# GpSimd reciprocal roots by a power and one Newton step, and the attention loop re-ordered, in a fused patch-embedding, attention and expert kernel

### Which function is being tuned?

```python
z = layernorm(layernorm(patches) @ W_proj + b_proj)        # 36 patches an image, 768 -> 256
h = concat([cls, z], 1) + pos_emb;  h = concat([h, txt], 1) # 1 + 36 + 77 tokens
x = layernorm(h)
c_kv = x @ W_dkv.T;  q = x @ W_dq.T @ W_uq.T               # 16 heads of 16 columns
attn = softmax(causal(q_lat @ c_kv.T / sqrt(hs)))
h = h + (attn @ c_kv) @ v_eff
x = layernorm(h)
weights = routing(x @ Wr / temperature)                    # 8 experts
h = h + sum_e weights_e * (silu(x @ Wg_e) * (x @ Wu_e)) @ Wd_e
```

### What was edited?

GpSimd's `scales` takes a power of the variance, with exponent -0.5, and one Newton step, where it took a seed and three steps; VectorE no longer makes the seed. The diff also re-orders the calls of every engine's attention loop: a pair's token transposes, latents, queries, keys and values are made up to one image earlier, queries and keys of pair p are drawn apart over two images, the third norm (`x2_*`) moves to images 7, 8, 11 and 13, the routing of the first chunk (`route(0)`, `logits_back(0)`, `distances`, `combined`) moves about one image earlier, and the copies of expert weights (`weights_high`, `weights_low`) go behind the exponentials and the scales. Ahead of the loop, memsets of the value tiles, the moments of patch tile 4, the token stores and the transfers of patch tile 5 and text change places, and pair 1 uses the bank `proj_b` for its token transposes.

```diff
             def scales(k):
                 ...
                 pool.wait_ge(seeds_ready, k + 1)
-                for _ in range(3):
-                    scaling.then(pool.tensor_tensor(t, yy, yy, ALU.mult))
-                    scaling.then(pool.tensor_tensor(t, t, v, ALU.mult))
-                    scaling.then(pool.tensor_scalar(t, t, -0.5, 1.5, ALU.mult, ALU.add))
-                    scaling.then(pool.tensor_tensor(yy, yy, t, ALU.mult))
+                scaling.then(pool.tensor_tensor(yy, v, power[0:w, 0:1].to_broadcast([w, at.stop - at.start]), ALU.pow))
+                scaling.then(pool.tensor_tensor(t, yy, yy, ALU.mult))
+                scaling.then(pool.tensor_tensor(t, t, v, ALU.mult))
+                scaling.then(pool.tensor_scalar(t, t, -0.5, 1.5, ALU.mult, ALU.add))
+                scaling.then(pool.tensor_tensor(yy, yy, t, ALU.mult))
                 pool.tensor_tensor(o[0:w, at], o[0:w, at], yy, ALU.mult).then_inc(scales_ready, 1)
...
             for n in range(NI):
-                if n in SPLITS:
-                    weights_low(SPLITS.index(n))
-                if n == 1:
+                if n == 0:
                     scales(3)
...
+                if n in SPLITS:
+                    weights_low(SPLITS.index(n))
                 pool.wait_ge(y_done, n + 1)
...
-                dve.tensor_scalar(r[0:w, at].bitcast(I32), newton[0:w, 0, at].bitcast(I32), -0.5, RSQRT_SEED,
-                                  ALU.mult, ALU.add).then_inc(seeds_ready, 1)
...
             # TensorE, ahead of the loop and in it
             scores(0)
+            tokens_transposed(1)
+            embed(5)
             maxima_transposed(0)
             scores(1)
+            latents(1)
             transposed_scores(0)
             maxima_transposed(1)
-            embed(5)
-            tokens_transposed(1)
-            latents(1)
             for s in range(4):
                 project_qk(1, s)
+            project_v(1)
+            tokens_transposed(2)
             for n in range(1, NI):
                 if n + 1 < NI:
                     scores(n + 1)
...
                 weighted(n - 1)
-                if n == 11:
-                    logits_back(0)
-                if n % 2 == 0:
-                    if g < G:
-                        project_qk(g, 0)
-                        project_qk(g, 1)
-                    if n in (6, 8, 10, 12):
-                        x2_transposed(n // 2 - 3)
+                if n % 2 == 1:
+                    p = (n + 3) // 2
+                    if p < G:
+                        latents(p)
+                    if n == 9:
+                        route(0)
                 else:
-                    if g < G:
-                        project_v(g)
-                    if g + 1 < G:
-                        tokens_transposed(g + 1)
+                    p = (n + 2) // 2
+                    if p < G:
+                        project_qk(p, 2)
+                        project_qk(p, 3)
+                        project_v(p)
+                    if n == 8:
+                        x2_transposed(1)
                 transposed_scores(n)
                 if n + 1 < NI:
                     maxima_transposed(n + 1)
                 weighted_transposed(n - 1)
-                if n % 2 == 0:
-                    if g < G:
-                        project_qk(g, 2)
-                        project_qk(g, 3)
+                if n % 2 == 1:
+                    p = (n + 3) // 2
+                    if p < G:
+                        project_qk(p, 0)
+                        project_qk(p, 1)
+                    if n in (7, 11, 13):
+                        x2_transposed((0, 2, 3)[(7, 11, 13).index(n)])
                 else:
-                    if g + 1 < G:
-                        latents(g + 1)
-                if n == 9:
-                    route(0)
-                if n == NI - 1:
-                    weights_back(0)
+                    p = (n + 4) // 2
+                    if p < G:
+                        tokens_transposed(p)
+                    if n == 10:
+                        logits_back(0)
+                    if n == 14:
+                        weights_back(0)
```

More of the change, by code:

```diff
@@ L137, in build @@
         temp = sb(ctx, "temp", [128, 2])
+        power = sb(ctx, "power", [128, 1])
         lgT = sb(ctx, "lgT", [NE, TC])
@@ L379, in two_tiles, with tokens_bank @@
             return ps[:, 0:2 * TG].rearrange("p (k t) -> p k t", k=2)
+        def tokens_bank(g):
+            return proj_b if g == 1 else trans
         def x2_cols(x, g):
@@ L463, in _ @@
             text(0)
-            for t in range(4, NTILE):
-                patches_in(t)
+            patches_in(4)
             sp.wait_ge(cls_made, 1)
             sp.dma_start(h[0:1, :, :], cls[0:1, 2:3, :].to_broadcast([1, NI, C])).then_inc(cls_put, 16)
-            text(1)
-            sp.dma_start(wr_raw[:, :, :], Wr.rearrange("(k p) n -> p k n", p=128)).then_inc(wr_in, 16)
-            sp.dma_start(temp[:, 0:1], temperature.partition_broadcast(128)).then_inc(wr_in, 16)
             def tokens_put(t):
@@ L482, in _ @@
             tokens_put(0)
+            patches_in(5)
+            text(1)
+            sp.dma_start(wr_raw[:, :, :], Wr.rearrange("(k p) n -> p k n", p=128)).then_inc(wr_in, 16)
+            sp.dma_start(temp[:, 0:1], temperature.partition_broadcast(128)).then_inc(wr_in, 16)
             stage_load(0)
@@ L559, in _ @@
             scaling = Steps(pool, pool_step)
+            scaling.then(pool.memset(power[:, :], -0.5))
             def scales(k):
@@ L607, in _ @@
             for n in range(NI):
-                if n in SPLITS:
-                    weights_low(SPLITS.index(n))
+                if n == 0:
+                    scales(3)
                 if n == 1:
-                    scales(3)
-                if n == 2:
                     embeddings(3)
                     embeddings(4)
+                if n == 2:
+                    scales(4)
                 if n == 3:
-                    scales(4)
-                if n == 4:
                     embeddings(5)
@@ L708, in high_x @@
                 after(act, cd_ps, g)
-                act.copy(xh[:, :, :], two_tiles(trans)).then_inc(xh_ready, 1)
+                act.copy(xh[:, :, :], two_tiles(tokens_bank(g))).then_inc(xh_ready, 1)
             def high_latents(g):
@@ L772, in weights_transposed @@
                 act.copy(wT[0:n, r, :], routing_bank(r)[0:n, 256:256 + T]).then_inc(wT_ready, 1)
+            patches_out(4)
             normalised(0)
@@ L776, in _ @@
             high_x(0)
-            patches_out(4)
             high_latents(0)
+            patches_out(5)
             qk_out(0, 0)
-            patches_out(5)
             qk_out(0, 2)
             values_out(0)
+            normalised(1)
+            embeddings_normalised(2)
+            high_x(1)
+            normalised(2)
+            high_latents(1)
+            exponentials(0)
+            qk_out(1, 0)
+            qk_out(1, 2)
+            values_out(1)
+            high_x(2)
             act.wait_ge(wr_in, 32)
@@ L785, in _ @@
             act.copy(wrh[:, :, 0:NE], wr_raw[:, :, :]).then_inc(wrh_ready, 1)
[L787 to L796, removed]
-                if n in (6, 8, 10, 12):
[L798 to L806, removed]
-                if n % 2 == 0:
-                    if g < G:
-                        qk_out(g, 0)
-                    if n == 2:
+            for n in range(1, NI):
+                if n == 8:
+                    x2_norm(1)
+                weighted_out(n - 1)
+                if n % 2 == 1:
+                    p = (n + 3) // 2
+                    if p < G:
+                        high_latents(p)
+                    if n in (7, 11):
+                        act.wait_ge(scales_ready, 6 if n == 7 else 8)
+                    if n in (7, 11, 13):
+                        x2_norm((0, 2, 3)[(7, 11, 13).index(n)])
+                    if n == 9:
+                        logits_out(0)
+                else:
+                    p = (n + 2) // 2
+                    if p < G:
+                        qk_out(p, 2)
+                        values_out(p)
+                    if n == 8:
+                        x2_high(1)
+                exponentials(n)
+                if n == NI - 1:
+                    weights_transposed(0)
+                if n % 2 == 1:
+                    p = (n + 3) // 2
+                    if p < G:
+                        qk_out(p, 0)
+                    if n in (7, 11, 13):
+                        x2_high((0, 2, 3)[(7, 11, 13).index(n)])
+                    if p + 1 < G:
+                        normalised(p + 1)
+                    if n == 1:
@@ L811, in _ @@
                         embeddings_normalised(3)
                         embeddings_normalised(4)
-                    if n == 4:
+                    if n == 3:
                         embeddings_normalised(5)
-                    if g + 1 < G:
-                        normalised(g + 1)
```

(139 more changed lines are left out.)

4 lines of the change are left out of this document (1 added, 3 removed).

### What does the profiler show before the change?

One profiled execution on the slowest core, in us unless ns is written; L12 is line 12 of the kernel. 1 busy time (PEld: TensorE's weight loads), 2 busy tenths in 40 slices (PEclk: granted clock), 3 DMA queues, 4 the chain that ended last, 5 costly groups with the idle time before them and its releaser, 6 DMA issues.

```text
span 473.6 us, 9983 instructions
## 1 busy us (share of the span) xinstructions
PE 421.0 (89%) x4029; PEld 369.9 (78%) x4029; DVE 250.9 (53%) x570; ACT 186.8 (39%) x326; POOL 151.7 (32%) x240
## 2 busy tenths in 40 slices
PE   3978679899797798879899999999999999999993
PEld 2857558688686687668799888999899999999992
DVE  2738626566665556644757732657434444353442
ACT  5322233465545545335386333732332323232230
POOL 4325100525163231213554322232332323222230
PEclk9998779899899999879999999999999999999998
DMA  7740000002021020202231020210203111021101
GB/s 203 199 128 9 11 2 3 11 12 72 1 69 34 38 68 3 69 2 63 86 84 43 20 43 24 77 37 24 42 22 79 21 39 38 24 67 33 41 1 39
DMA packets 12442, 22.27 MB, mean 47 GB/s; under 512 B 1939, under 2 KB 10559, under 8 KB 12268
## 3 DMA queue, kind: packets, MB, share of 16 engines
q1 hardware_dynamic: 12396, 21.63, 17.8%
HBM read 19.09 MB, written 1.93 MB: 44 GB/s over the span
## 4 chain that ended last, share of the span: by engine, by line
PE 69%; DVE 8%; issue 6%; ACT 5%; DMA 5%; POOL 4%; SPq 2%; POOLq 0%; DVEq 0%; ACTq 0%
PE ring L88 10%; PE ring L90 10%; PE ring L89 10%; PE ring L1418 5%; PE proj_a L88 4%; PE proj_a L89 4%; PE proj_a L90 4%; DMA raw<-in_attn_weights 3%; PE trans L88 3%; PE trans L90 3%; PE trans L89 3%; PE psY L1493 2%; DVE mx L1017 2%; PE psY L1339 1%; PE ring L1426 1%
## 5 line engine op out<-in xcount | busy, mean ns | idle before, releaser
L636 POOL TENSOR_TENSOR hf<-sg,wu 128x456 f32<-128x456 f32 x64 | 74.7, 1171 | 154.8 <-DVE wu L1226 113.7
L88 PE MATMUL ring<-x2h,expert_w_hi 128*128 128x456 f32 x256 | 94.5, 369 | 2.1 <-DVE wu L1226 2.1
L90 PE MATMUL ring<-x2l,expert_w_hi 128*128 128x456 f32 x256 | 94.6, 369 | 0.0
L89 PE MATMUL ring<-x2h,expert_w_lo 128*128 128x456 f32 x256 | 94.5, 369 | 0.0
L1226 DVE TENSOR_TENSOR wu<-ring,wb 128x456 f32<-128x456 f32 x64 | 40.1, 632 | 86.0 <-PE ring L90 72.1
L843 ACT ACTIVATE sg<-ring 128x456 f32<-128x456 f32 x64 | 35.4, 553 | 108.6 <-PE ring L90 108.3
L1233 DVE TENSOR_TENSOR hl<-hf,hh 128x456 fp32r<-128x456 f32 x64 | 53.2, 839 | 22.9 <-ACT hh L850 21.4
L88 PEld LDWEIGHTS ring<-x2h,expert_w_hi 128*128 128x128 f32 x256 | 48.0, 188 | 7.6 <-issue 2.5
L89 PEld LDWEIGHTS ring<-x2h,expert_w_lo 128*128 128x128 f32 x256 | 48.1, 188 | 5.0
L90 PEld LDWEIGHTS ring<-x2l,expert_w_hi 128*128 128x128 f32 x256 | 48.0, 187 | 4.8
L850 ACT CAST hh<-hf 128x456 fp32r<-128x456 f32 x64 | 36.2, 572 | 36.1 <-POOL hf L636 36.0
(11 more groups left out here) (231 smaller groups left out, 768.9 us busy)
## 6 DMA issues: line engine op xcount, KB each, us to landing
wb<-routing_rows SPq DMA_DIRECT2D x32, 228.0 KB, 3.2
stage<-in_expert_weights SPq DMA_DIRECT2D x8, 768.0 KB, 4.4
praw<-in_patches SPq DMA_DIRECT2D x5, 324.0 KB
out_tokens<-res SPq DMA_DIRECT2D x4, 384.0 KB
h<-in_txt SPq DMA_DIRECT2D x2, 616.0 KB
raw<-in_attn_weights SPq DMA_DIRECT2D x1, 1024.0 KB, 15.6
wproj<-in_W_proj SPq DMA_DIRECT2D x1, 768.0 KB, 8.2
h<-emb SPq DMA_DIRECT2D x16, 36.0 KB
```

Of the source, the lines that this page charges most:

```text
L88: pe.matmul(out, whi, xhi, start=first, stop=False)
L89: pe.matmul(out, wlo, xhi, start=False, stop=False)
L90: return pe.matmul(out, whi, xlo, start=False, stop=last)
L636: pool.tensor_tensor(hf[m][:, :], sg[m][:, :], wu[m][:, :], ALU.mult).then_inc(hf_ready, 1)
```

### How long did it take before?

| what | us |
|---|---|
| time, median of 3 | 475.26 |
| the profiled execution's own time | 475.3 |
| its span | 473.6 |
| TensorE busy in the span | 421.0 (89%) |
| VectorE busy | 250.9 (53%) |
| ScalarE busy | 186.8 (39%) |
| GpSimd busy | 151.7 (32%) |

### What was expected?

In attention the order of the queues was taken as the bound, with TensorE waiting. Waits 7.5 us, roots 1 and earlier work with the clock 1.5 sum to 10 us: 465 us, 8 times in 10 between 456 and 473.

### Did it help?

Faster: a run takes 3.5% less time than it did.

The changed kernel takes 459.38 us (median of 4 runs, 455.73 to 460.88) where the kernel before takes 475.35 us (475.04 to 476.95). The ratio is 0.9646, with a 95% interval from 0.9578 to 0.9714, so it is 13.6 to 20.1 us faster, 16.8 by the ratio and 16.0 by the medians' difference. The profiled execution took 457.9 us, with a span of 456.2 us, 17.4 us shorter than before. The later comparisons ran on two other chips, where the kernel before had medians of 477.74 and 478.53 us, so they are told by ratios to the kernel before on the same chip; on the second of them four of its seven runs were slow ones, which the ratios leave out. A ratio told in us is taken of 475.35 us.

A forecast was written before the change was run, and what follows sets the result against it.

The forecast's parts named there:

- The expert stage keeps its length: Behind 240 us, TensorE is busy 226.19 of 230 us at full clock with unchanged work, so no change in length.
- Four named waits of TensorE: Attention loop: waits for logits (3.6 us), third norm's low halves (3.2), early tokens (3.2), third norm's tokens (1.4); 7.5 us won.
- The work ahead of the loop and the clock: Ahead of the attention loop: earlier memsets and stores, and a clock that dips less, may give 1.5 us more.
- The roots: GpSimd's roots in attention: eight of twelve steps go, a power is added; mostly off the chain, so 1 us won.
- The power's price: GpSimd's added power: shown by no row; at no more than two 0.28 us steps, a group gains about 1.7 us.
- The strongest way to the other side: Power takes several microseconds, roots stay on the chain three pairs, 2 us a group lost, no wait removed: about 480 us.

### Why was the prediction right in kind and too small in size?

The main cause of the 16 us is the order of the queues, and most of it lies ahead of the loop over the images, where the second pair of images (pair 1) is prepared. With the new order ahead of the loop alone the kernel took 0.9739 of the time before (0.9669 to 0.9809), 12.4 of the 16.8 us that the full ratio of 0.9646 means. With all of the new order and the old roots it took 0.9666, 3.5 us less again, and the new roots give the last 1.0. In the profiled executions the same three steps are 10.3, 3.0 and 4.1 of 17.4 us. With the new roots alone the kernel took 0.9876. Below, an image starts when TensorE begins its weighted values; the start of image 0 is the end of the work ahead of the loop.

- **The expert stage keeps its length.** Forecast so, and right: from its first product to the end it took 259.4 us before (214.25 to 473.6) and 259.8 after (196.37 to 456.2).
- **Four named waits of TensorE, 11.4 us, of which two thirds were counted as won (7.5 us).** The waits for logits, for the third norm's low halves and for its tokens went entirely, and 1.8 us of that for early tokens stayed, so 9.6 us went. (The early tokens are those of the first pair, ahead of the loop; that wait was down to 2.1 us in a run that had moved nothing ahead of it.) The reason given for counting only part, that an order which ends one wait lengthens another, was right and stronger than thought: the wait for the maxima rose from 4.0 to 10.8 us, and a new one for the routing weights took 4.1. The forecast did not name the largest group of waits that the loop's order ended, 7.8 us at the scores of a pair's first image, right behind that pair's projections. They stayed with the new order ahead of the loop alone (7.9 us), and are gone with all of it. What the order of the loop is worth in the end was sized too large all the same, 3.0 us in the trace and 3.5 by the times: it won 11.8 us between images 0 and 12 (113.8 to 102.0) and lost 8.5 between images 12 and 15 (22.5 to 31.0).
- **The work ahead of the loop and the clock, counted as 1.5 us together.** This is the term that was mis-sized most. The order ahead of the loop alone gave 12.4 us by the times and 10.3 in the trace, and moving only pair 1 brought the weighted values of image 0 from 74.86 to 63.84 us. The forecast named memsets and stores there, and not pair 1. Its transposes, latents and projections stood behind the maxima of the first two images, and TensorE waited at six places between 48.6 and 74.9 us, 7.6 us together (4.1 for these maxima, 3.5 along pair 1's own chain), at a clock of 0.76 to 0.87. The same stretch after has two waits, 1.1 us together, at a clock of 1.00. The clock's share over the whole span is about the 6.8 us by which the same 4029 matmuls became shorter.
- **The roots, counted as 1 us because the new order takes them off the chain.** Right by the times: in the new order, old roots against new ones made 0.2%, 1.0 us, within the intervals. The traces show more: with the old roots in the new order TensorE still waited behind two groups, 2.4 us longer than with the new ones, and a stretch at a lower clock (0.83 from 34 to 44 us) cost another 1.7. So two groups lay on the chain in the new order, one of them put there by it, where three had before; that is less than most of them taken off. In the old order the new roots alone gave 1.24%, 5.9 us (2.9 to 8.8), and 3.3 us in the trace, three groups at 1.1. Whether the two gains add up is not shown: the order's 15.9 us and the roots' 5.9 are more than the 16.8 measured, but their intervals are wider than the excess, and by the traces 13.3 and 3.3 are less than 17.4. The power's price was set too low: it took 1.02 us, some four times the 0.28 us interval of a step rather than two, and a group became 1.1 us shorter rather than 1.7.
- **The strongest way to the other side, a power of several microseconds with the roots on the chain, about 480 us.** It did not come: the dearest power took 1.18 us. GpSimd stood idle for 6.4 us ahead of the one that began at 84.53 us, waiting for VectorE's variances.

In the sum, 10 us were forecast and 16 measured. That the time of 459.38 us lies inside the range forecast, 456 to 473, is in part luck: the loop's waits were counted at 7.5 us and its order gave 3.0 to 3.5, the work ahead of the loop and the clock at 1.5, where the order ahead of the loop alone gave 10.3 to 12.4, and the two errors went opposite ways. Larger parts stood against each other than the forecast saw: 13.2 us won by image 0, 13.4 between images 0 and 12, and 8.7 lost between images 12 and 15. Of the second part, putting the copies of expert weights back ahead of the exponentials undid 7.5 us in the trace, though the times show only 0.65%. Of the loss, moving the routing one image later undid 3.4 us, and the first expert products gave that back at a granted clock of 0.50. The loss is idle time of TensorE, which was busy for 17.5 us of that stretch before and 17.3 after. A VectorE operation of 0.18 us, held to 3.3 us beside GpSimd's copy of expert weights, stands ahead of a 6.0 us wait of TensorE; how much of the loss goes when the copy is moved is open.

### What carries over to other kernels?

Read the waits of a pipelined loop's start as a stretch of its own: there, a producer chain with nothing between its steps cost idle time and a lower clock at once, and the new order ahead of the loop gave 10.3 of 17.4 us in the trace, 12.4 of 16.8 by the times. Ask of each wait that a new order ends what will be waited for in its place: here 11.8 us won in the loop came out as 3.0. When work is moved earlier, look at what the other engines do at its new place: here a small operation landed under another engine's long copy.

### What did the runs show of the hardware?

A VectorE operation between SBUF tiles can be held until a GpSimd operation that began before it ends. `x2n`, 0.41 us at other times, took 3.28 us, and ended 0.15 us after GpSimd's copy (115.14 + 3.49 = 118.63 us, against 118.78):

```profile
115.14 3.49 POOL L609 TENSOR_TENSOR expert_w_lo<-stage,expert_w_hi 128x1536 fp32r<-128x1536 f32 x1
```

```profile
115.50 3.28 DVE L1071 TENSOR_SCALAR x2n<-h,rstd,offset 114x256 f32<-114x256 f32 x1
```

The same happened at 163.44 us to a product of 114x32 (3.29 us). Maxima, which VectorE reduces from PSUM, show nothing of the kind: all 32 took 1.09 to 1.11 us after the change, and two of them ran from 95.50 to 97.62 us, beside a copy from 95.68 to 99.16. The Trainium skill's page "SBUF — State Buffer", section "Who interferes with whom", states that VectorE's two-port modes, and its operations with two SBUF inputs while GpSimd reads SBUF, share a port pair with GpSimd, that the one to issue second blocks until the first is done, and that `tensor_reduce` does not contend. These rows agree: both held operations began 0.2 to 0.4 us after the copy, and no maximum was held. VectorE was busy for 7.1 us longer than before (258.0 against 250.9) with eight instructions fewer; the two holds are 6.0 of it.

GpSimd's power took 0.71 us for 2 columns and 1.06 for 3 (108 partitions), 1.02 for 4 and 1.18 for 5 (114 partitions), where a multiplication took 0.19 to 0.20 us for each of them.

TensorE's granted clock fell behind its longest wait of the loop. The 30 score matmuls that began at 158.97 us took 1.03 us, at a granted clock of 1.00 (2.4 GHz); those at 172.04 us, behind the wait of 6.0 us, took 1.92, at 0.50 (1.2 GHz) from 170.26 to 174.30 us:

```profile
158.97 1.03 PE L1436 MATMUL ring<-qk 32*114 32x114 f32 x30
...
170.26 0.72 PE L1492 MATMUL ring<-mdiag,keys 32*114 32x456 f32 x2 [5.96 <-DVE mx L1035]
...
172.04 1.92 PE L1436 MATMUL ring<-qk 32*114 32x114 f32 x30
```

The four runs of the changed kernel, at 455.73, 457.90, 460.86 and 460.88 us, stand in the order of their mean granted clocks, 0.979, 0.976, 0.962 and 0.962.
